# One program for two attentions of a decoder layer, batch b+1 of the first beside batch b of the second

## What was changed

The two programs become one, `paired_attention`. A prologue runs the self attention of batch 0 and the scores of batch 1. A body for batch i of the top-32 attention then runs 16 units of selection, and between the units of each engine's program stand the jobs of the self attention: exponentials and gather of batch i+1 in units 0 to 8, and loading, projections, scores and maxima of batch i+2 from unit 1 on. The two use one bank of PSUM (`j_bank`) for projections and turns, and two banks each for scores. The inverse sums are no longer taken from the 32 best scores: the value tile has columns of ones, so that the gather gives the sums, and GpSimd normalises per half batch. GpSimd also adds the residual, and it scales the rows and copies them to x, which VectorE did. ScalarE takes the exponentials of the scores after the first round of a selection instead of after the last. The weights of the two attentions and some tiles lie in the space of the experts' up matrices; six of these are loaded after the last self attention, two in the following phase.

The diff is cut to its core. Lines of the new function that the old one has too are shown as added.

```diff
+    def pool_scale(self, nc, pool, i, x_all):
+        pool.wait_ge(self.rstd_ready, i + STEP)
+        pool.sem_inc(self.carrier, 1)
+        for qt in range(QT):
+            last = nc.gpsimd.tensor_scalar(self.y[:, qt, :], self.y[:, qt, :], self.moments[:, qt, 0:1],
+                                           self.rstd[:, qt:qt + 1], ALU.subtract, ALU.mult)
+        last.then_inc(self.scaled, STEP)
+        pool.wait_ge(self.scaled, i + STEP)
+        nc.gpsimd.tensor_copy(batch_of(x_all, i), self.y[:, :, :].rearrange("p t c -> p (t c)"))            .then_inc(self.done, STEP)
...
+def paired_attention(nc, a, g, ws, wc, here, there, prefetch):
...
+        def batches(engine, body):
+            body(0, False, True, True)
+            with engine.Fori(STEP, (B - 3) * STEP + 1, STEP) as i:
+                body(i, True, True, True)
+            body(last_base - STEP, True, True, False)
+            body(last_base, True, False, False)
...
+            @block.sync
+            def _(sp):
...
+                load(0)
+                sp.wait_ge(ws.loaded, ws.loads)
+                prefetch(sp, "down")
+                with sp.Fori(STEP, last_base + 1, STEP) as j:
+                    load(j)
+                sp.wait_ge(s_norm.done, B * STEP)
+                prefetch(sp, "up")
...
+            @block.gpsimd
+            def _(pool):
...
+                def c_take(j):
+                    pool.wait_ge(s_norm.done, j + STEP)
+                    wait_reuse(pool, c_xT_ps, j)
+                    nc.gpsimd.tensor_copy(c_xb[:, :, :].rearrange("p t c -> p (t c)"), batch_of(g.x_all, j))\
+                        .then_inc(c_xb_ready, STEP)
...
+                def s_residual(i):
+                    pool.wait_ge(s_ctx_ready, i + STEP)
+                    wait_reuse(pool, s_norm.done, i)
+                    nc.gpsimd.tensor_tensor(s_norm.y[:, :, :], s_ctx[:, :, :], fold(batch_of(g.x_all, i), QT), ALU.add)\
+                        .then_inc(s_norm.summed, STEP)
+                def c_residual(i):
+                    pool.wait_ge(c_y_ready, i + STEP)
+                    nc.gpsimd.tensor_tensor(c_norm.y[:, :, :], c_norm.y[:, :, :], fold(batch_of(g.x_all, i), QT),
+                                            ALU.add).then_inc(c_norm.summed, STEP)
+                def scale_rows(norm, i):
+                    norm.pool_rstd(nc, pool, i, g.minus_half)
+                    norm.pool_scale(nc, pool, i, g.x_all)
+                def subtract(i, u):
+                    pool.wait_ge(c_dropped_ready, i + u + 1)
+                    nc.gpsimd.tensor_tensor(prob[:, u % 2, :, :], kept[:, u % 2, :, :], prob[:, u % 2, :, :],
+                                            ALU.subtract).then_inc(c_p_ready, 1)
+                def body(i, later, following, third):
+                    for u in range(UNITS):
+                        if u:
+                            subtract(i, u - 1)
+                        elif later:
+                            subtract(i - STEP, UNITS - 1)
+                        if u == 0 and following:
+                            split_maxima(i + STEP, 1)
+                        if u == 1 and third:
+                            s_take(i + 2 * STEP)
+                        if u == 5 and later:
+                            c_normalize(i - STEP, 1)
+                        if u == 7 and following:
+                            s_normalize(i + STEP, 0)
+                        if u == 8 and later:
+                            c_residual(i - STEP)
+                        if u == 9 and later:
+                            scale_rows(c_norm, i - STEP)
+                        if u == 10 and following:
+                            s_normalize(i + STEP, 1)
+                            s_residual(i + STEP)
+                        if u == 11 and following:
+                            scale_rows(s_norm, i + STEP)
+                        if u == 12:
+                            c_normalize(i, 0)
+                            if following:
+                                c_take(i + STEP)
+                        if u == 13 and third:
+                            split_maxima(i + 2 * STEP, 0)
...
+            @block.tensor
+            def _(pe):
...
+                def s_score(i, m, d):
+                    qt = d // 2
+                    n = d % 2 * 2
+                    pe.wait_ge(s_qk_ready, i + (m + 1) * HALF)
+                    if m == 0 and d == 0:
+                        wait_reuse(pe, s_exp_ready, i)
+                    else:
+                        pe.wait_ge(s_max_ready, i + m * HALF + d * 2)
+                    for j in (n, n + 1):
+                        rows = slice(32 * j, 32 * j + 32)
+                        nc.tensor.matmul(fold(s_banks[j % 2][:, :], 2), s_both[rows, m, 0, qt * P:(qt + 1) * P],
+                                         s_alone[rows, m, :, 1, :], start=True, stop=True).then_inc(s_s_ps, 1)
+                def mirror(i, m, d):
+                    kt = d // 2
+                    n = d % 2 * 2
+                    if m == 0 and d == 0:
+                        pe.wait_ge(s_max_ready, i + STEP)
+                    else:
+                        pe.wait_ge(s_exp_ready, i + m * HALF + d * 2)
+                    for j in (n, n + 1):
+                        rows = slice(32 * j, 32 * j + 32)
+                        nc.tensor.matmul(fold(s_banks[j % 2][:, :], 2), s_both[rows, m, 1, kt * P:(kt + 1) * P],
+                                         s_alone[rows, m, :, 0, :], start=True, stop=False)
+                    pe.wait_ge(maxT_ready, i + (m + 1) * HALF)
+                    for j in (n, n + 1):
+                        rows = slice(32 * j, 32 * j + 32)
+                        nc.tensor.matmul(fold(s_banks[j % 2][:, :], 2), g.ones16[rows, :], maxT[rows, :, :],
+                                         start=False, stop=True).then_inc(s_t_ps, 1)
+                def c_score(i, u):
+                    m, qt, j = unit(u)
+                    if u % HALF == 0:
+                        pe.wait_ge(c_qk_ready, i + (m + 1) * HALF)
+                    wait_reuse(pe, c_s_read, i + u - 1)
+                    rows = slice(32 * j, 32 * j + 32)
+                    nc.tensor.matmul(fold(c_banks[u % 2][:, :], 2), qT[rows, m, qt * P:(qt + 1) * P],
+                                     kz[rows, m, :, :], start=True, stop=True).then_inc(c_s_ps, 1)
+                def c_turn(i, u):
+                    pe.wait_ge(c_p_ready, i + u + 1)
+                    wait_reuse(pe, c_pt_ready, i + u)
+                    for h in range(2):
+                        for kt in range(QT):
+                            c = (h * QT + kt) * P
+                            last = nc.tensor.transpose(t_bank[:, c:c + P],
+                                                       prob[:, u % 2, h, kt * P:(kt + 1) * P], g.ident[:, :])
+                    last.then_inc(c_tp_ps, 1)
...
+                def body(i, later, following, third):
+                    n = i + STEP
+                    for u in range(UNITS):
+                        if u + 1 < UNITS:
+                            c_score(i, u + 1)
+                        elif following:
+                            c_score(n, 0)
+                        if u % 2 == 1:
+                            if u > 1:
+                                c_gather(i, u - 2)
+                            elif later:
+                                c_gather(i - STEP, UNITS - 1)
+                        if following:
+                            if u in (4, 8):
+                                s_gather(n, u // 4 - 1)
+                            if u < 8:
+                                mirror(n, u // 4, u % 4)
+                        if third and u >= 9:
+                            s_score(n + STEP, (u - 9) // 4, (u - 9) % 4)
+                        if u:
+                            c_turn(i, u - 1)
+                        elif later:
+                            c_turn(i - STEP, UNITS - 1)
+                        if third and u == 15:
+                            s_score(n + STEP, 1, 3)
+                        if u == 0:
+                            if following:
+                                pe.wait_ge(maxT_ready, n + HALF)
+                            c_qk(i, 1)
+                        if u == 2:
+                            pe.wait_ge(c_qk_ready, i + STEP)
+                            c_v(i)
+                        if u == 3:
+                            pe.wait_ge(c_v_ready, i + STEP)
+                            if following:
+                                turn_maxima(n, 1)
+                        if u == 4 and later:
+                            if following:
+                                pe.wait_ge(maxT_ready, n + STEP)
+                            c_turn_raw(i - STEP, 1)
+                        if u == 5:
+                            if later:
+                                turn_context(i - STEP)
+                            if third:
```

(253 more changed lines are left out.)

752 lines of the change are left out of this document (329 added, 423 removed).

## The computation

```python
def _L1_attn_ref(embeddings, w_qkv):
    ...
    scores = jnp.einsum('bnqd,bnkd->bnqk', q, k) / jnp.sqrt(jnp.float32(h))
    probs = jax.nn.softmax(scores, axis=-1)
    ctx = jnp.einsum('bnqk,bnkd->bnqd', probs, v)
    ...
def _L1_xattn_ref(query, key, value, Wq, bq, Wk, bk, Wv, bv, Wo, bo):
    q = _split_heads(query @ Wq.T + bq, B, Q)
    k = _split_heads(key @ Wk.T + bk, B, KV)
    v = _split_heads(value @ Wv.T + bv, B, KV)
    scores = jnp.einsum('bhqd,bhkd->bhqk', q, k) / SCALE
    top_scores, top_idx = jax.lax.top_k(scores, min(TOPK, KV))
    w = jax.nn.softmax(top_scores, axis=-1)
    top_v = jnp.take_along_axis(v[:, :, None, :, :], top_idx[..., None], axis=3)
    out = jnp.einsum('bhqk,bhqkd->bhqd', w, top_v)
    return out.transpose(0, 2, 1, 3).reshape(B, Q, HID) @ Wo.T + bo
...
x = _layernorm(x + _L1_attn_ref(x, L1_attn_w_qkv), axis=-1)
x = _layernorm(x + _L1_xattn_ref(x, ctx_1024, ctx_1024, ...), axis=-1)
x = _layernorm(x + _L1_ffn_ref(x, ...), axis=-1)
```

## Where the time went without the edit

| | before |
|---|---|
| median of three runs | 2300.53 us |
| profiled execution, its own time | 2299.69 us |
| span of the profile | 2297.9 us |
| busy PE / DVE / ACT / POOL | 1851.8 / 1423.8 / 843.4 / 723.9 us |
| granted clock of TensorE, mean | 0.824 |

### Profiler output for the unedited kernel

How to read it: one execution, slowest core, us unless ns; L and a number is a source line. 1 busy time by engine, 2 the same in 40 slices (tenths; PEclk the granted TensorE clock), 3 DMA queues, 4 the chain that set the end, 5 groups by cost and what they waited for, 6 DMA issues and landing times. The chain is left out here.

```text
span 2297.9 us, 38662 instructions
## 1 busy us (share of the span) xinstructions
PE 1851.8 (81%) x9300; PEld 1176.7 (51%) x9301; DVE 1423.8 (62%) x4596; ACT 843.4 (37%) x2181; POOL 723.9 (32%) x1040
## 2 busy tenths in 40 slices
PE   5979997499999459884888778887887865999990
PEld 4855554367666334442444444444444453776660
DVE  2544443444444445544999999999999925444445
ACT  1214443111111035552666656665656531111110
POOL 1321111022232111112555554554555511223221
PEclk9989999599999779996676766666667577999995
DMA  7300000301001271000000000000000031110103
GB/s 258 132 9 11 9 9 1 133 30 34 32 33 33 66 262 64 0 1 28 6 1 6 2 5 5 1 6 1 5 5 1 1 115 35 34 32 32 34 28 112
DMA packets 57870, 92.62 MB, mean 40 GB/s; under 512 B 5968, under 2 KB 47760, under 8 KB 57232
## 3 DMA queue, kind: packets, MB, share of 16 engines
q1 hardware_dynamic: 36592, 57.50, 7.2%
q0 software_dynamic: 7488, 20.46, 2.8%
q10 hardware_dynamic: 13664, 13.38, 1.9%
HBM read 74.81 MB, written 16.52 MB: 40 GB/s over the span
## 5 line engine op out<-in xcount | busy, mean ns | idle before, releaser
L1539 DVE MATCH_REPLACE8 c_rest<-c_top,c_rest 128x256 f32<-128x256 f32 x768 | 308.4, 409 | 0.8 <-issue 0.8
L2023 ACT ACTIVATE e_hid<-e_raw 128x512 f32<-128x512 f32 x156 | 98.3, 630 | 529.5 <-DVE e_raw L2053 529.5
L1535 DVE MAX8 c_top<-c_rest 128x8 f32<-128x256 f32 x768 | 286.8, 414 | 0.8
L1973 PE MATMUL e_u<-w_up,e_xgT 128*128 x624 | 285.4, 601 | 1.9 <-DVE e_xgT L2033 1.4
L1994 PE MATMUL e_yb<-w_down,e_hidT 128*128 x1248 | 282.5, 380 | 1.1 <-DVE e_hidT L2041 1.1
L1994 PEld LDWEIGHTS e_yb<-w_down,e_hidT 128*128 128x128 f32 x1248 | 231.7, 191 | 30.3 <-issue 2.5
L1268 PE MATMUL c_t<-ident,c_prob 128*128 128x128 f32 x512 | 119.6, 376 | 148.7 <-POOL c_prob L1169 148.5
L1268 PEld LDWEIGHTS c_t<-ident,c_prob 128*128 128x128 f32 x512 | 76.1, 185 | 292.2 <-POOL c_prob L1169 280.7
L1285 PE MATMUL c_o<-c_probT,c_val 128*32 128x128 f32 x1024 | 217.5, 385 | 0.0
L1160 POOL TENSOR_TENSOR c_inverse<-c_sums,minus_one 128x2 f32<-128x2 f32 x128 | 88.3, 690 | 378.4 <-ACT c_prob L1440 378.4
L2053 DVE TENSOR_TENSOR e_raw<-e_u,r_bias_up 128x512 f32<-128x512 f32 x156 | 107.9, 692 | 147.1 <-PE e_u L1973 147.1
(11 more groups left out here) (299 smaller groups left out, 3190.4 us busy)
## 6 DMA issues: line engine op xcount, KB each, us to landing
w_up<-in_L_up SPq DMA_DIRECT2D x16, 1024.0 KB, 13.9
w_down<-in_L_down SPq DMA_DIRECT2D x16, 1024.0 KB, 12.6
r_bias_up<-in_L_b_up SPq DMA_DIRECT2D x2, 4096.0 KB, 18.3
k_rows<-ys ACTq DMA_DIRECT2D x32, 256.0 KB, 2.9
c_cT<-in_ctxT SPq DMA_DIRECT2D x16, 256.0 KB, 2.7
x_rows<-x_all SPq DMA_DIRECT2D x2, 2048.0 KB, 8.4
x_all<-in_x ACTq DMA_DIRECT2D x1, 2048.0 KB, 13.5
e_bias_down<-in_L_b_down SPq DMA_DIRECT2D x2, 1024.0 KB, 4.5
```

The costliest lines, as they stand in the source:

```text
L1535: nc.vector.max(top8[:, u % 2, h, r, :], src[h]).then_inc(top_step, 1)
L1539: last = nc.vector.match_replace(rest[:, u % 2, r % 2, h, :], top8[:, u % 2, h, r, :], src[h], NEG)
L1973: last = nc.tensor.matmul(up_bank[c][:, :], xgT[:, k, :], g.w_up[:, bass.ds(at, 512)], start=k == 0, stop=k == KC - 1)
L2023: nc.scalar.activation(hid[:, c * 512:(c + 1) * 512], raw[:, c * 512:(c + 1) * 512], func)\
```

## Forecast, written ahead of the run

VectorE was taken to bound the selection: first selection at 893, plus 850 is 1743, plus 24 for the end is 1767 instead of 1860, 93 us less: 2207 us, range 2168 to 2262.

## On the chip

Slower: a run takes 3.7% more time than it did.

The changed kernel takes 2385.84 us, median of four executions (2379.91 to 2391.23), where the kernel before takes 2300.20: a ratio of 1.0372, interval 1.0346 to 1.0397. It is 86 us slower. 93 us less were forecast.

A forecast was written before the change was run, and what follows sets the result against it.

The forecast's parts named there:

- 850 were forecast: Selection's stretch: about 110 us a batch for six batches and 96 for two, 850 us in all.
- VectorE's work: Selection's stretch: 96 us a batch, plus 11 us of maxima and about 1 us of moments, less residual sum and scaling.
- 18 of them waits for maxima: Ends of bodies in six batches: a pair of maxima waiting for its score may cost 3 us.
- the self attention's 254 us: Self attention from 820.4 to 1074.1 us, ahead of the selection; seven batches of it were to go under the selection.
- The step that failed: Selection's stretch: VectorE sets the pace, busy 540 of 550 us before, while TensorE has 444.
- TensorE's 4.9 us a unit: Selection before the change: TensorE's need in each 6.0 us unit, at a clock of 0.67.
- the 2.8 us of the added score products: Selection's units: what two kinds of self-attention score matmuls would add to TensorE, 2.8 us a unit.
- run in pairs on different rows of the array: Self attention's score matmuls: the reason given for holding the TensorE-bound case unlikely.
- The case called unlikely: Selection's units: clock does not rise, nothing overlaps, 7.6 us a unit, about 2330 us; held unlikely, slower overall 0.05.
- waits on the one bank that projections and turns share: Merged bodies: smaller waits of in-order queues, held likelier than the TensorE case; the range leans upwards for them.
- A second term: Prologue, batch 0: its sum at 867.3 us, then normalisation, projections, first score and eight maxima; first selection at 893.
- the sum: VectorE's work per batch plus prologue and end; for GpSimd's part, the end was estimated at 24 us instead of 18.

## Afterwards

### Why the prediction was wrong

**The main cause.** The merged program is held by TensorE's jobs, which a low clock makes long. In the changed kernel TensorE was granted 0.60 of its full clock while the selection ran (0.50 from 1256 to 1264 us, 1.00 from 1272 to 1276), and its products took longer for it: a record of a score product 1056 ns in the median, 692 with six extra products, at 0.89. Six useless products a unit raised the clock to 0.89 and took 80 us off, from 2386 to 2306 us, with not one other line changed but the order of two waits; 78 of these are in the stretch of the selection, which had taken 965 us where 850 were forecast. Neither engine is full in it: VectorE is busy 817 us and TensorE 823, and the engines wait for each other's jobs. With the clock left low (0.63) and shorter products (queries and keys in bfloat16) the kernel took 2280 us, its prologue shortened as well. In the kernel before, the same useless products raised the clock of the selection from 0.66 to 0.96 and changed nothing (2299.8 against 2299.2 us): there VectorE alone was the limit, busy 754 of 767 us. Why the clock stays at 0.60 while TensorE is busy 85% of the time is not shown; the runs show only that added products raise it.

**What was right.** VectorE's work: with the maxima, the second moments and without the residual and the scaling it was put at 850 us, some 18 of them waits for maxima, and it is busy 817 us. That most of the self attention's 254 us would vanish from the front also held: 134 are left there.

**The step that failed.** The forecast said that VectorE would go on setting the pace with TensorE's work hidden behind it, and called unlikely the case in which TensorE's 4.9 us a unit and the 2.8 us of the added score products do not overlap with anything and "the clock does not rise". VectorE did not set the pace: it waited for 148 of the 965 us. The forecast's reason was that these products run in pairs on different rows of the array. They do: with the clock up (1.00 from 1272 to 1276 us), a single score product of the selection took 1.12 us, and a pair of the self attention's 1.13; a product is two records here.

```profile
1272.84 1.12 PE L1416 MATMUL c_s<-c_kz,c_qT 32*128 32x512 f32 x2
...
1274.75 1.13 PE L1347 MATMUL s_b<-w_up 32*128 32x512 f32 x4 [0.22 <-ACT w_up L1630]
```

But the kernel before ran four of them together in the same time:

```profile
1011.61 1.14 PE L721 MATMUL s_b<-s_alone,s_both 32*128 32x512 f32 x8
```

With two score banks the merged program runs two at a time, so the change doubles what such a score product costs TensorE, and at a clock of 0.50 a pair took 2.08 us (from 839.59). The clock was 0.60 against the 0.67 of before, with TensorE showing itself busy for 823 of 965 us. A busy share at a low clock was read as room that a rising clock would give; it did not rise. The case called unlikely gave 7.6 us a unit, and measured were 965 / 128 = 7.5, but this nearness is in part luck: TensorE is busy 6.4 us of the 7.5, and the rest is time in which the engines wait for each other, which that case did not have.

**Where the waits come from.** VectorE waited 142 us in the stretch: 68 for copied scores, 59 for the two sums ahead of the moments, 16 for maxima. The names mislead. Taking the moments one unit later removed the 59 us and gained only 18 (2368 us), because the other waits grew; moving eight of ScalarE's jobs later gained nothing (2391 us). In this stretch only what shortens TensorE's jobs gained more than 30 us: the clock (965 to 887 us) and bfloat16 scores (to 893). The forecast had thought waits on the one bank that projections and turns share likelier: TensorE waited there 9 us in the stretch for ScalarE to empty it (4.4 and 4.2 us). No run gave it a second bank, so its whole price stays open.

**A second term, mis-sized: the prologue.** It was put at 73 us, from the time that the kernel before took to the first sum of the self attention, and took 134. The kernel before has six score banks and two halves in flight; the merged program has two score banks, and goes in steps of product and maxima that do not overlap. Four banks for batch 0 alone cut the prologue to 105 us and the kernel to 2352 us. A faster clock with two banks gave 11 us (122). The rest beside the banks, some 30 us, was not taken apart; that it is the longer chain of one batch alone is not shown.

**A third, smaller: GpSimd.** Scaling a tile of 128x256 took it 1.22 us against VectorE's 0.41, and a power of 128x16 values 2.91 us. Neither was in the sum. Putting the scaling back on VectorE, with the moments one unit later, brought 28 us (2358 us), but 18 of them came with the later moments alone. With six extra products, later moments and four banks the scaling on VectorE brought 12 us (2288 to 2275 us), at the same clock of 0.87.

With all three made smaller, that is six extra products a unit, four banks, the scaling on VectorE and the moments one unit later, the kernel takes 2251 us: 2.1% less than before the change (interval 1.9 to 2.3%). Of the way to the 2207 us of the forecast, some 30 us are then left in the prologue (103 against 73) and 18 in the stretch (868 against 850). The idea of the merge is sound by that; the way it was built gave its gain back.

### What to carry to other kernels

Before work is moved under an engine that sets the pace, read the granted clock of TensorE beside its busy share: 81% busy at a clock of 0.67 is no free time if the clock stays there, and a kernel that does not mind the low clock can come to mind it. When a merged program waits under many names, test one shared cause, such as the clock or TensorE's work, before reordering queues: the waits named here moved from one name to another until TensorE's time was changed. And count the PSUM banks that each phase has left after a merge: two instead of four cost 29 us in the prologue, and two instead of six let two score products share the array (1.13 us) where four did (1.14 us).

### What the runs showed of the hardware that was not expected

More work made TensorE faster: the granted clock was 0.60 with no extra product, 0.79 with three and 0.89 with six per unit over the stretch of the selection. With four banks, later moments and extra products in the prologue as well, it was 0.87 with six and 0.90 with ten, and the time rose with ten from 2288 to 2350 us. In that kernel with six the clock fell from 1.00 at 1016 to 1020 us to 0.50 at 1024, while GpSimd scaled the self attention's sum and TensorE had gaps; that the gaps are the cause is not shown.

Small operations on GpSimd in the changed kernel, in ns, the second and third beside 688 ns for a power of 128x2 in the kernel before:

```profile
L166 POOL TENSOR_SCALAR c_y<-c_y,c_moments,c_rstd x16: 1218/1225/1230, 1148.9 to 1942.6; 128x256 f32<-128x256 f32 x16
...
L1196 POOL TENSOR_TENSOR s_inverse<-s_tokens,minus_one x16: 2899/2916/2935, 898.6 to 1784.9; 128x16 f32<-128x16 f32 x16
L1196 POOL TENSOR_TENSOR c_inverse<-c_tokens,minus_one x16: 2895/2914/2932, 1044.5 to 1924.6; 128x16 f32<-128x16 f32 x16
```

Eight times the columns took four times as long; VectorE's reciprocal of 128x16 took 257 ns in the kernel before.
